# A copy of the ramp 0..63 in PSUM for the one-hots of two counting sorts

### Which function is being tuned?

```python
h = jnp.maximum(_layernorm(x), 0.0)
# layer 0: row, col = src, dst
W_k = ssp(edge_attr @ wk1_w + wk1_b) @ wk2_w + wk2_b
keys_j = W_k[:, None, :] * h_keys[col] @ wkl_w + wkl_b
qk = jnp.sum(h_queries[row] * keys_j, -1) / jnp.sqrt(DK)
ex = jnp.exp(qk - segment_max(qk, row)[row])
alpha = ex / (segment_sum(ex, row)[row] + 1e-16)
aggr = segment_sum(alpha[:, :, None] * msg_j, row)
...
# layer 1
e = leaky_relu(el[src] + er[dst], 0.2)
alpha = softmax of e over the edges of each dst
rst = segment_sum(alpha[:, :, None] * feat[src], dst)
...
```

### What was edited?

A second ramp of 128 x 64 float32 is kept in PSUM, filled once per sort by a copy from the ramp in SBUF: in the sort by `dst` in the second half of a tile that also holds the histogram's sums, in the sort by `src` in a bank of its own. The one-hots of the ranks, which compared a bf16 ramp in SBUF with digits in SBUF, and those of the histogram in the sort by `dst`, which compared a float32 ramp in SBUF, read the ramp in PSUM instead. The histogram of the phase ahead of the sorts goes on reading the ramp in SBUF. Shapes, outputs and the order of instructions stay.

```diff
 class Rank:
-    def __init__(self, nc, sb, ps, sem, n):
+    def __init__(self, nc, sb, ps, sem, n, ramp):
+        self.ramp = ramp
...
 def rank_onehots(nc, E, R, keys, tiles_, par):
-    nc.vector.tensor_tensor(R.ohhi[:, par], bc(E.iotab[:, None, None, :], [P, GS, 2, B]),
+    nc.vector.tensor_tensor(R.ohhi[:, par], bc(R.ramp[:, None, None, :], [P, GS, 2, B]),
                             bc(keys[:, 0, tiles_][:, :, None, None], [P, GS, 2, B]), ALU.is_equal)
-    nc.vector.tensor_tensor(R.ohlo[:, par], bc(E.iotab[:, None, :], [P, GS, B]),
+    nc.vector.tensor_tensor(R.ohlo[:, par], bc(R.ramp[:, None, :], [P, GS, B]),
                             bc(keys[:, 1, tiles_][:, :, None], [P, GS, B]), ALU.is_equal).then_inc(R.oh_ready, 1)
...
-def histogram_onehots(nc, dve, E, H, parts, g, q, tiles_):
+def histogram_onehots(nc, dve, E, H, parts, g, q, tiles_, ramp):
...
-        last = nc.vector.tensor_tensor(H.oh[:, q, k], bc(E.iota[:, None, 0:B], [P, GS, B]),
+        last = nc.vector.tensor_tensor(H.oh[:, q, k], bc(ramp[:, None, :], [P, GS, B]),
...
 class Hist:
-        self.ps = ps(n + "_hps", [B, B], F32)
+        both = ps(n + "_hps", [P, 2 * B], F32)
+        self.ps, self.ramp = both[0:B, 0:B], both[:, B:2 * B]
...
 def phase_sort_src(nc, E, sem):
+        ramp = pst("rampS", [P, B], F32)
...
+                    nc.vector.tensor_copy(ramp, E.iota[:, 0:B])
...
-        R = Rank(nc, tmp, pst, sem, "RS")
+        R = Rank(nc, tmp, pst, sem, "RS", ramp)
...
 def phase_front(nc, E, a, sem):
-                                              bass.ds(it * (2 * NG * G) + (par * 2 + q) * GS, GS))
+                                              bass.ds(it * (2 * NG * G) + (par * 2 + q) * GS, GS), E.iota[:, 0:B])
...
 def phase_sort_dst(nc, E, a, sem):
+                    nc.vector.tensor_copy(HS.ramp, E.iota[:, 0:B])
...
-        R = Rank(nc, tmp, pst, sem, "RD")
+        R = Rank(nc, tmp, pst, sem, "RD", HS.ramp)
...
-                        histogram_onehots(nc, dve, E, HS, (E.hiS0, E.loS0), it * 2 + par, par, group(it, par))
+                        histogram_onehots(nc, dve, E, HS, (E.hiS0, E.loS0), it * 2 + par, par, group(it, par), HS.ramp)
```

### What does the profiler show before the change?

One profiled execution on the slowest core, in us unless ns is written; L12 is line 12 of the kernel. 1 busy time (PEld: TensorE's weight loads), 2 busy tenths in 40 slices (PEclk: granted clock), 3 DMA queues, 4 the chain that ended last, 5 costly groups with the idle time before them and its releaser, 6 DMA issues. The chain is left out here.

```text
span 3318.4 us, 48946 instructions
## 1 busy us (share of the span) xinstructions
PE 2135.4 (64%) x13480; PEld 1428.3 (43%) x13481; DVE 1762.3 (53%) x3763; ACT 562.8 (17%) x1223; POOL 1426.1 (43%) x1373
## 2 busy tenths in 40 slices
PE   7756666663576767665765653565537454978996
PEld 3443343331343434434654522454436344865333
DVE  5666665664566656565876655222645565643001
ACT  4512222321111111112320010000000000012221
POOL 2017777776377777771000000377677771000000
PEclk9975555555555555555557855555555555579998
DMA  9941111111433333324534700255334343210000
GB/s 142 283 129 38 34 35 37 35 34 46 144 98 93 95 94 94 93 77 122 160 90 149 231 6 0 66 141 135 81 82 102 79 86 48 68 46 1 0 0 10
DMA packets 146349, 274.12 MB, mean 83 GB/s; under 512 B 51919, under 2 KB 58848, under 8 KB 146172
## 3 DMA queue, kind: packets, MB, share of 16 engines
q1 hardware_dynamic: 84828, 164.84, 17.5%
q0 software_dynamic: 52608, 91.35, 12.6%
q10 hardware_dynamic: 8864, 17.36, 1.4%
HBM read 180.08 MB, written 96.50 MB: 83 GB/s over the span
## 5 line engine op out<-in xcount | busy, mean ns | idle before, releaser
L1515 POOL DMA_INDIRECT y_g<-table,srcI x464 | 458.7, 989 | 392.6 <-POOLq L2571 220.8
L830 POOL DMA_INDIRECT by_src<-payS,RS_row x464 | 481.8, 1038 | 214.4 <-issue 145.7
L2506 POOL DMA_INDIRECT by_dst<-payD,RD_row x416 | 452.0, 1086 | 189.9 <-issue 117.7
L1614 PE MATMUL y_ps<-rows,y_val 128*128 x1248 | 285.7, 421 | 66.8 <-DVE y_val L1747 58.1
L1614 PEld LDWEIGHTS y_ps<-rows,y_val 128*128 128x128 f32 x1248 | 272.1, 331 | 102.2 <-issue 102.2
L1747 DVE SCALAR_TENSOR_TENSOR y_val<-y_nodes,keyD,y_lg 128x128 f32 x624 | 172.0, 347 | 106.2 <-issue 106.2
L1947 PE MATMUL d_ps<-d_hn,d_w1T 128*128 128x448 f32 x448 | 183.4, 556 | 17.8 <-ACT d_hn L1992 17.8
L1278 POOL MEMSET n_sel<- 68x64 f32 x1 | 0.1, 148 | 392.4 <-POOLq L1132 392.4
L357 PE MATMUL S_hps<-S_hoh 128*64 128x64 bf16 x416 | 32.6, 242 | 195.6 <-DVE S_hoh L343 195.6
L771 PE MATMUL psKV<-scratch,ohDT 128*128 x464 | 71.7, 287 | 126.4 <-DVE payS L812 126.4
L191 PE MATMUL RS_psP<-RS_ohlo,RS_ohhi 128*128 128x512 f16 x472 | 123.8, 444 | 43.3 <-DVE RS_ohlo L178 43.3
(11 more groups left out here) (545 smaller groups left out, 4591.7 us busy)
## 6 DMA issues: line engine op xcount, KB each, us to landing
by_src<-unset POOLq DMA_DIRECT2D x8, 3770.0 KB
l_rows<-by_src SPq DMA_DIRECT2D x58, 520.0 KB
a_rows<-by_src SPq DMA_DIRECT2D x58, 520.0 KB, 4.6
rows<-by_dst_h SPq DMA_DIRECT2D x78, 292.0 KB
by_dst_h<-y_g ACTq DMA_DIRECT2D x58, 292.0 KB
RS_line<-line_src SPq DMA_DIRECT2D x60, 256.0 KB, 3.2
lineD<-line_dst SPq DMA_DIRECT2D x60, 256.0 KB, 3.2
y_line<-line_dst SPq DMA_DIRECT2D x60, 256.0 KB
```

Of the source, the lines that this page charges most:

```text
L830: nc.gpsimd.indirect_dma_start(out=E.ss_rows, out_offset=bass.IndirectOffsetOnAxis(ap=R.row[:, par, j:j + 1], axis=0), in_=pay[:, par, j, ...
L1515: nc.gpsimd.indirect_dma_start(out=g[:, par, j, :], out_offset=None, in_=E.table1, in_offset=bass.IndirectOffsetOnAxis(ap=E.srcI[:, i * GS ...
L1614: nc.tensor.matmul(psA[u][:, bass.ds(at[WIN + j], 1), 0:V], val[:, u, j], rows[:, u, bass.ds(at[j], 1), 0:V], start=False, stop=False)
L2506: nc.gpsimd.indirect_dma_start(out=E.sd_rows, out_offset=bass.IndirectOffsetOnAxis(ap=R.row[:, par, j:j + 1], axis=0), in_=pay[:, par, j, ...
```

### How fast was the old version?

| | us |
|---|---|
| median of three runs | 3321.33 (3321.01 to 3324.85) |
| the profiled execution: its own time | 3320.1 |
| the profiled execution: its span in the trace | 3318.4 |
| PE busy | 2135.4 (64%) |
| DVE busy | 1762.3 (53%) |
| POOL busy | 1426.1 (43%) |
| ACT busy | 562.8 (17%) |

### Faster or slower?

Faster: a run takes 2.1% less time than it did.

The kernel with the ramp in PSUM takes 3249.77 us (median of four runs, 3246.77 to 3253.15) against 3322.83 us before: a ratio of 0.9787, 95% interval 0.9775 to 0.9799, or 73 us less. The profiled execution took 3248.01 us, with a span of 3246.3 us, 72.1 us shorter than before.

A forecast was written before the change was run, and what follows sets the result against it. GpSimd's issue of scatters was taken to bound both sorts. Up to 75.9 us of stretch would go, less 10 us that stays: 3321 - 66 = 3255 us, range 3243 to 3285; chance of faster 0.94.

The forecast's parts named there:

- That GpSimd's issue of scatters paces both sorts: Both sorts: GpSimd's issue is the limit; scatters at their medians plus 0.30 us need 527 us (dst) and 595 us (src).
- the 6 and 10 us that the prediction left for other waits: Sorts by dst and src: only some 6 and 10 us of the scatter stretches remain for other waits.
- What holds a scatter: Both sorts: a scatter starting under a one-hot with two SBUF inputs takes 1.53 us, not 0.97, as if begun at its end.
- The one-hots' own time: VectorE's one-hots should last as long as before: 1.23 us for 1024 columns.
- the doubling that was the way to a slower kernel: Sort by src: float32 ramp adds about 0.6 us in each of 58 groups, 107 us, giving 3352 us; slower 0.02.
- The 10 us taken off: Both sorts: 10 us of stretch stays, for other two-SBUF-input VectorE work beside the first sort and late row numbers or payload.
- the 75.9 us of stretch: Scatters' busy time above their median, 49.7 us by dst and 26.2 us by src; up to all of it goes.

### Why was the prediction nearly right, and where it took off too much?

The main cause of the 73 us is that VectorE's one-hots, its compares of the digits with the ramp, no longer hold up GpSimd's scatters (its indirect DMAs). With both inputs in SBUF, a one-hot delays a scatter that starts under it until the one-hot is nearly done: before the change all 57 scatters that started under a high rank one-hot in the sort by `src` were held until 0.12 to 0.13 us before its recorded end, by 24.0 us in all. With the ramp in PSUM, none of the 55 that started under one was stretched. With the copies of the ramp put back into SBUF, and nothing else undone, the kernel took 3319.16 us against 3316.62 us before the change, and the scatters' busy times were back at 453.9 and 480.4 us.

- **That GpSimd's issue of scatters paces both sorts.** Right. The prediction took it that the scatters and the 0.30 us between two of them set the length of both sorts. With the change GpSimd's scatters are busy 70.2 us less, the two sorts last 69.5 us less, and the span is 72.1 us shorter. No new wait took the gain: VectorE's wait for landings in the sort by `dst` fell from 167.1 to 122.3 us. Beyond the 0.30 us gaps GpSimd's only idle time inside the sorts is a pause of 1.6 to 3.9 us once in every 112 scatters, 6.1 us in all in the sort by `dst` and 9.1 us in the sort by `src` after the change (5.2 and 9.6 us before): most of the 6 and 10 us that the prediction left for other waits. What causes the pauses stays open.

- **What holds a scatter.** Right for the one-hots, and now shown: the prediction had it that a one-hot with two inputs in SBUF holds a scatter until it ends. With the high digits in PSUM in place of the ramp, in the sort by `src`, the kernel took 3251.05 us, and none of 54 scatters under the high one-hot was stretched. For the one-hots it is the count of inputs in SBUF. The Trainium skill, page "SBUF — State Buffer", section "Who interferes with whom", says that a VectorE instruction with two SBUF inputs contends with a GpSimd instruction that reads SBUF, since the second input comes through the read interface that the two engines share. These runs agree with it; the interface itself no trace here shows. What the prediction missed is that a compare with one tensor in SBUF holds scatters too, as told below.

- **The one-hots' own time.** Right: the prediction had them last as long with a float32 ramp in PSUM. A high one-hot of the sort by `src` took 1224 ns from PSUM against 1225 ns, so the doubling that was the way to a slower kernel did not come.

- **The 10 us taken off.** The prediction took 10 us off the 75.9 us of stretch for other VectorE work with two SBUF inputs and for row numbers or payload that come late. This term was mis-sized: 66 us and 3255 us were forecast, 73 us and 3249.77 us measured. In the sort by `dst` nothing remained: the scatters' busy time of 402.3 us is 416 times the median of 0.967. The other work with two SBUF inputs there, a difference of two tiles that cost 4.3 us before, is unchanged, but the scatters come at other moments: only two of 416 start under it, and neither is stretched. With the ramp of the histogram's one-hots alone back in SBUF it cost 4.3 us again, so that it cost nothing here is luck of the timing. In the sort by `src` 5.7 us of busy time over the median remained, and not under what the prediction named: 5.1 us lie under two compares of a broadcast line with the lane number, which have one tensor in SBUF; before the change they had cost 2.0 us. So 70.2 of the 75.9 us went; the other 3 of the 73 us are within the spread of the four runs, 3246.77 to 3253.15 us. Row numbers and payload that come too late cost nothing: after the change each group's were ready at least 1.8 us before its first scatter, from the second group on. GpSimd's waits for the payload in the sort by `src`, 71.1 us in all against 68.7 us before, are the wait of 64 us ahead of the first scatter and gaps of 0.30 us.

- **Part by part.** With the ramp in PSUM for the histogram's one-hots alone the kernel took 3301.33 us, 15.3 us less than the 3316.62 us before the change, and 16.4 us of stretch had lain under them. With it there for the ranks' one-hots alone it took 3265.41 us, 51.2 us less. The sum, 66.5 us, is below 73 us by no more than the intervals of these times allow. The traces show the shortfall too: the two sorts, from first to last start, are 15.0 and 46.6 us shorter, 61.6 us together against 69.5 us. Each part left out also shifts the scatters onto other instructions: the rank one-hots cost the sort by `dst` 35.0 us in place of 29.2 when the histogram's no longer did, and with the ranks' ramp alone in PSUM the compare with the lane cost it 5.0 us and the difference still its 4.3 us.

### What carries over to other kernels?

Where GpSimd paces a stage with indirect DMAs, compare the longest of them with the median, and look in the timeline at what VectorE runs when the long ones start. If those are instructions with two inputs in SBUF, put either of the inputs into PSUM: here a table of 64 numbers did it, at no cost to VectorE, and was worth 2.1% of the kernel. Instructions that seem harmless in one timeline may be met in the next, once the engine beside them runs faster.

### What did the hardware show beyond that?

The compare of a line with the lane number (128x1024 bf16 to f16) has one tensor in SBUF and still holds scatters: after the change all 16 that start under the one of L186 in the sort by `src` are stretched, by 2.8 us in all. The timeline after:

```profile
883.27 1.22 DVE L177 TENSOR_TENSOR RS_ohhi<-rampS,keysS 128x1024 f16<-128x1024 f32 x1 [0.16 <-DVE RS_tmp L290]
883.89 0.98 POOL L834 DMA_INDIRECT by_src<-payS,RS_row  x1 [0.30 <-issue]
...
885.01 0.48 DVE L186 TENSOR_SCALAR RS_ohT<-RS_line,lane 128x1024 f16<-128x1024 bf16 x1
885.18 1.16 POOL L834 DMA_INDIRECT by_src<-payS,RS_row  x1 [0.31 <-issue]
```

It does 1024 columns in 0.48 us, where the one-hot of the same width needs 1.22 us. The Trainium skill, page "SBUF — State Buffer", section "Who interferes with whom", says that a `tensor_scalar` can run in a 2-port mode and can then contend with GpSimd; the 16 stretched scatters agree. The mode itself no trace here shows, and the column of lane numbers lies in SBUF as well; which of the two holds the scatter was not tried. The stretch that is left in the sort by `src` is 5.5 us.

The hold goes one way for the one-hots: in the kernel before, the 60 high one-hots of the sort by `src` took between 1218 and 1227 ns, though in 57 of them a scatter was under way, for 0.22 to 0.90 us, when they began. The compare is itself held by a scatter. From the timeline after:

```profile
538.59 0.97 POOL L2511 DMA_INDIRECT by_dst<-payD,RD_row  x1 [0.30 <-issue]
539.10 0.68 DVE L186 TENSOR_SCALAR RD_ohT<-RD_line,lane 128x1024 f16<-128x1024 bf16 x1
```

It begins 0.51 us after the scatter and takes 0.68 us. In the sort by `src` after the change, the 26 compares with the lane that began 0.47 to 0.75 us after a scatter's start took 0.49 to 0.76 us, and the 47 that began sooner after one took 0.47 to 0.48 us.
